# Post-norm transformer layer: the statistics of the first norm taken together, behind the last group of the output projection

**Trace summary.** How to read it: one execution, slowest core, us unless ns; L and a number is a source line. 1 busy time by engine, 2 the same in 40 slices (tenths; PEclk the granted TensorE clock), 3 DMA queues, 4 the chain that set the end, 5 groups by cost and what they waited for, 6 DMA issues and landing times.

```text
span 2867.3 us, 54685 instructions; the slowest of 8 cores (2848.4 to 2867.3 us)
## 1 busy us (share of the span) xinstructions
PE 2777.6 (97%) x21664; PEld 1124.9 (39%) x21664; DVE 1049.0 (37%) x1340; ACT 2307.8 (80%) x2237; POOL 717.0 (25%) x917
## 2 busy tenths in 40 slices
PE   6999999999998999999999999999999999999988
PEld 2444333333343334343443344433433343434343
DVE  3423333243333433443234333442244334432442
ACT  3322999999998999999999999999999999999410
POOL 0000000222232312251234123322333122512454
PEclk9999999999999999999999999999999999999999
DMA  9726998424463446444564457344634464445457
GB/s 286 258 96 149 158 164 155 140 100 137 148 222 125 166 145 208 181 168 142 164 210 140 155 189 238 137 144 136 230 137 166 151 221 163 166 134 167 139 168 239
DMA packets 119211, 483.35 MB, mean 169 GB/s; under 512 B 18096, under 2 KB 37680, under 8 KB 99120
## 3 DMA queue, kind: packets, MB, share of 16 engines
q0 software_dynamic: 67600, 240.21, 29.5%
q1 hardware_dynamic: 51360, 239.64, 24.2%
HBM read 453.60 MB, written 61.87 MB: 180 GB/s over the span
## 4 chain that ended last, share of the span: by engine, by line
PE 86%; issue 4%; DVE 4%; DMA 3%; ACT 2%; SPq 1%; POOL 0%; DVEq 0%; ACTq 0%; POOLq 0%
PE ps_od L429 35%; PE pf L369 16%; PE ps_s L400 15%; PE pf L368 10%; PE ps_od L427 3%; PE ps_s L299 3%; PE pf L316 2%; ACT es_sb L642 2%; PE ps_od L316 1%; DMA w_sb<-w_scr 1%; DMA h_sb<-x 1%; DVE dd_sb L786 1%; SPq L933 1%; DMA xst<-xt 1%; DMA xst<-wv 0%
## 5 line engine op out<-in xcount | busy, mean ns | idle before, releaser
L642 ACT ACTIVATE es_sb<-ps_s 128x1024 bf16<-128x1024 f32 x2048 | 2076.7, 1023 | 207.6 <-PE ps_s L400 95.5
L429 PE MATMUL ps_od<-es_sb,v_sb 64*128 64x512 bf16 x7008 | 1804.6, 378 | 0.0
L429 PEld LDWEIGHTS ps_od<-es_sb,v_sb 64*128 64x128 bf16 x7008 | 595.4, 94 | 652.4 <-PE ps_od L429 281.7
L400 PE MATMUL ps_s<-q_sb,k_sb 64*128 64x512 bf16 x4096 | 782.2, 378 | 31.3 <-ACT es_sb L642 11.8
L1068 POOL DMA_DIRECT2D w_sb<-w_scr x768 | 418.9, 547 | 1497.3 <-PE pf L369 1153.9
L369 PE MATMUL pf<-w_sb,hT_sb 64*128 64x512 bf16 x2824 | 725.0, 377 | 0.0
L369 PE MATMUL pf<-h1T_sb,w_sb 64*128 64x512 bf16 x2520 | 649.7, 378 | 0.0
L888 DVE TENSOR_SCALAR hT_sb<-pf,b_pp 128x512 bf16<-128x512 f32 x256 | 190.2, 743 | 522.1 <-PE pf L369 422.3
L400 PEld LDWEIGHTS ps_s<-q_sb,k_sb 64*128 64x128 bf16 x4096 | 200.7, 94 | 361.5 <-issue 109.5
L369 PEld LDWEIGHTS pf<-w_sb,hT_sb 64*128 64x128 bf16 x2824 | 261.9, 94 | 142.3 <-issue 1.0
L776 DVE COPY raw_sb<-ps_od 128x512 f32<-128x512 f32 x64 | 44.3, 692 | 726.5 <-PE ps_od L427 726.5
(11 more groups left out here) (72 smaller groups left out, 1554.0 us busy)
## 6 DMA issues: line engine op xcount, KB each, us to landing
w_sb<-w_scr POOLq DMA_DIRECT2D x768, 256.0 KB, 4.2
v_sb<-v_scr SPq DMA_DIRECT2D x64, 1536.0 KB, 7.7
k_sb<-k_scr SPq DMA_DIRECT2D x56, 1024.0 KB, 10.9
xst<-xt SPq DMA_DIRECT2D x16, 1024.0 KB, 12.9
w_scr<-w POOLq DMA_DIRECT2D x32, 512.0 KB, 11.8
h_sb<-x SPq DMA_DIRECT2D x32, 512.0 KB, 15.2
y<-h_sb SPq DMA_DIRECT2D x32, 512.0 KB, 10.3
v_scr<-vst POOLq DMA_DIRECT2D x8, 1536.0 KB, 7.2
```

Source lines behind the costliest of these rows:

```text
L400: m = e.matmul(ps_s[g % 2][:, hh * 512:(hh + 1) * 512], k_sb[p % 2][hh * 64:(hh + 1) * 64, kc * 128:(kc + 1) * 128], q_sb[hh * 64:(hh + 1) ...
L429: m = e.matmul(ps_od[hh][:], vals, probs, start=(kc == 0 and part == "lo"), stop=(kc == 31 and part == "hi"), tile_position=(r.start, 0))
L642: e.activation(es_sb[g % NES][:], ps_s[g % 2][:], AF.Exp, scale=SCALE,).wait_op(pe_s, g + 1, "sem-ge").then_inc(act_exp, 1)
```

**Starting point.**

| what | value |
|---|---|
| time, median of 3 runs | 2865.84 us (2861.24 to 3074.87) |
| the profiled execution's own time; its span, slowest core | 2868.86 us; 2867.3 us |
| spans of the 8 cores | 2848.4 to 2867.3 us |
| TensorE (PE) busy | 2777.6 us (97%) |
| ScalarE (ACT) busy | 2307.8 us (80%) |
| VectorE (DVE) busy | 1049.0 us (37%) |
| GpSimd (POOL) busy | 717.0 us (25%) |
| chain that ended last | PE 86%, issue 4%, DVE 4%, DMA 3%, ACT 2% |
| statistics, L801, 128 of them | 88.9 us, 694 ns each |
| aggregates, L805, 64 of them | 13.4 us, 209 ns each |

**Task.**

```python
def _L0_attn_ref(x, Wq, bq, Wk, bk, Wv, bv, Wo, bo):
    q = _split_heads(x @ Wq + bq, h)
    k = _split_heads(x @ Wk + bk, h)
    v = _split_heads(x @ Wv + bv, h)
    pattern = jnp.einsum('bhid,bhjd->bhij', k, q) * scale
    prob = jax.nn.softmax(pattern, axis=-2)
    out = jnp.einsum('bhis,bhid->bhsd', prob, v)
    concat = out.transpose(0, 2, 1, 3).reshape(b, s, h * dv)
    return concat @ Wo + bo

def _L0_ffn_ref(x, w1, b1, w2, b2):
    h = jax.nn.gelu(jnp.einsum('bse,eh->bsh', x, w1) + b1, approximate=False)
    return jnp.einsum('bsh,he->bse', h, w2) + b2

x = _layernorm(x + _L0_attn_ref(x, ...), axis=-1)
x = _layernorm(x + _L0_ffn_ref(x, ...), axis=-1)
```

**Change tried.** In `dve_post` the two statistics of each 128 tokens, which stood behind each eviction of a Wo group, and their aggregate are moved behind the last of the eight evictions, all in one stretch. The reciprocal deviations on ScalarE (`act_post`), the applies on VectorE, and the first two residuals on GpSimd (`gp_post`, from steps 19 and 22 to 24 and 31) are placed later. No operation is added or taken out.

```diff
         def act_post(e, pq):
             l = 0
             for tp in range(2):
-                while l < due(32 * (tp + 1)) + 4:
+                while l < due(U_D) + 5 + 2 * tp:
                     yield
                     l += 1
                 act_rstd(e, pq, 0, tp)
...
                     e.wait_ge(gp_bo, 4 * pq + tt + 1)
                     e.tensor_tensor(h[tt][:, cols], pf[gi % 2][:], h[tt][:, cols],
                                     ALU.add).then_inc(dve_fill, 1)
-                    e.wait_ge(dve_fill, n + 1)
+            for tt in range(4):
+                while l < due(U_D) + 2 + tt:
+                    yield
+                    l += 1
+                e.wait_ge(dve_fill, group(pq, 2 * tt + 1) + 1)
+                for half in range(2):
                     dve_stats(e, pq, 0, tt, half)
                 nst += 2
                 e.wait_ge(dve_st, nst)
                 dve_mean_var(e, pq, 0, tt)
             for tt in range(2):
-                while l < due(U_D) + 2 + tt:
+                while l < due(U_D) + 8 + 2 * tt:
                     yield
                     l += 1
                 dve_apply(e, pq, 0, tt)
...
                 for tt in range(4):
-                    if l == (19, 22, 36, 39)[tt]:
+                    if l == (24, 31, 36, 39)[tt]:
                         gp_residual(e, pq, tt)
```

**Forecast.** TensorE, busy for 97% of the span, was taken to bound the kernel. The terms, 6 us at the end of Wo and 4 us in the tail, summed to 10 us (0.35%), giving 2856 us, range 2846 to 2866.

**After the run.** New time over old: 0.9952, so close to no change.

The changed kernel takes 2858.05 us (median), the kernel before 2870.69 us in the same comparison. The ratio is 0.9952, with a 95% interval of 0.9936 to 0.9969: 0.48% faster, about 13.8 us of 2870.69, by the interval 8.9 to 18.4 us. (The two medians count some runs in a slower state of the chip, which the ratio leaves out.) The profiled execution of the changed kernel took 2854.37 us; the spans of its cores are 2838.5 to 2852.8 us, against 2848.4 to 2867.3 us before.

The account below looks back on a forecast made before the run.

Parts of the forecast that it names:

- the waits: End of Wo in woven blocks: about 1.0 of some 1.7 us of each TensorE wait for L861 goes, 6 us over six.
- the tail: Tail: with residuals at steps 24 and 31, that quarter's remaining loads are issued ahead of them, giving 3 to 4 us.
- 1.03 us off each wait: Ahead of the seventh Wo eviction: the sixth group's statistics and aggregate, 1510.25 to about 1511.28, are taken out of the way.
- What stayed: VectorE at the end of Wo in woven blocks: the pair's copies, reciprocals and products stay.
- What was added lies off the path: VectorE: eight statistics and four aggregates, about 6.4 us in one stretch, run while it has no group to evict.
- The other side: Residual at step 31 holds back FFN's first weights 6.1 us in all eight blocks: 49 us more, about 2905 us.
- its two terms: The shorter waits for L861 at the end of Wo, 6 us, and the shorter tail, 3 to 4 us.

**Why the prediction was right.**

**The main cause.** The kernel became 0.48% faster (ratio 0.9952) because two waits of TensorE became shorter. The first is in the woven blocks, where the rest of a block's layer runs inside the attention of the next. In six of them VectorE's seventh eviction of Wo (L861) came late, behind the normalisation of a finished pair of heads; the sixth group's statistic and aggregate stood ahead of that and made it later. Without them TensorE's waits for these evictions fell from 10.3 to 3.3 us on the slowest core, and about as much on all eight. With that one statistic and aggregate moved alone, the waits fell to 4.5 us and the kernel's ratio was 0.9970. The second is in the tail, which runs alone after the last block's attention. There GpSimd's first residual held back weights that TensorE ran out of; with the residuals' new places alone the tail was 4.2 us shorter (154.4 to 150.2 us, medians of the cores) and the ratio 0.9966.

**The sum.** The forecast was 6 us for the waits and 3 to 4 us for the tail, 10 us in all and 2856 us. The traces give 7.0 and 3.9 us, 10.9 us; the timing gives 13.8 us with an interval of 8.9 to 18.4. That the 2858.05 us came within 2 us of the forecast is partly luck: the gain was larger than forecast, and the kernel before stood at 2870.69 instead of 2865.84 us. The forecast took 1.03 us off each wait, from the start of the statistic to the end of the aggregate (0.69 + 0.21 us of work and the pauses around them). The seventh eviction in fact follows the sixth by 1.12 us less (7.71 to 6.59 us), since a pause ahead of the statistic went too: VectorE had waited there for its own eviction to end.

**What stayed.** The forecast left the pair's copies, reciprocals and products in place, and so the waits do not vanish: 3.3 us over six blocks remain. From the pair's first copy to the seventh eviction, with the sixth among them, VectorE still needs 7.8 us, 3.37 us of that in the reciprocals.

**What was added lies off the path.** Eight statistics and four aggregates in one stretch took 6.1 us (1509.66 to 1515.72), while VectorE had no group to evict; it was then idle for 5.5 us until ScalarE's result came. TensorE gives back little: in the woven blocks it now waits twice for the normalised tokens, 0.9 us in all and the same on every core, where before it did not. The stretch of statistics does not bring these waits by itself: they are gone on every core with the residuals alone put back, and they are absent too with the residuals alone moved. At the first of them two of VectorE's applies, beside residuals of GpSimd, took 2.08 and 2.23 us, where in the next block the same two took 0.8 us each; why is open:

```profile
942.20 2.08 DVE L814 TENSOR_SCALAR h1b_sb<-h_sb,mv_sb,rs_sb 128x1024 bf16<-128x1024 f32 x1
944.80 2.23 DVE L814 TENSOR_SCALAR h1b_sb<-h_sb,mv_sb,rs_sb 128x1024 bf16<-128x1024 f32 x1
```

**The other side.** The forecast named as the strongest way to a slower kernel that the second residual, moved to step 31, holds back the FFN's first weights by 6.1 us in every block. It did not: with the residuals' places alone, TensorE waited for weights in the woven steps after the first 900 us only once, on one core of eight (3.1 us), and there, as in the first 900 us, GpSimd was held up by another job than the residual (last section).

**What the forecast did not see** is that its two terms hang together. It priced them as independent. The statistics, applies and ScalarE's operations moved without the residuals lengthen the tail by 4.9 us (154.4 to 159.3 us), because the apply comes later and GpSimd, which issues the weights in order, waits 3.22 us for it before it even begins the residual. Moving the residuals is what keeps the first gain as well as what brings the second.

**The short bar of a load.** The Trainium skill, "Perfetto Trace Analysis", section "DMA Instruction — SWDGE (GPSIMD)", says that the profiled end of a DMA that GpSimd issues is the end of making its descriptors, not the arrival of the data. This case agrees as far as it can show it: such a load shows as 0.54 us on GpSimd, and the profile's list of DMA issues gives 4.2 us from issue to landing. So the short bar does not show how urgent a load is; in the tail before, the residual ahead of the next loads delayed them by its whole 6.2 us.

**What to carry to other kernels.**

Where several jobs stand in one engine's program order, look for the one whose result another engine waits for, and move out of its way only what stands ahead of it on that engine: 0.9 us of work in each block, moved past one eviction, was worth most of what moving eight statistics was. On an engine that both computes and issues loads, as GpSimd does here, every computation delays the loads behind it (6.2 us by a residual), and so does the time that it spends waiting to begin (3.22 us more); when its input moves, its place must move too. A term of 4 to 7 us in 2860 is read from the trace's waits and stretches on all cores, since the timing alone cannot tell it from its neighbours.

**What the runs showed that was not expected.**

In the first 900 us the TensorE of some cores waits for FFN weights, once or twice: on three of eight cores before (3.0 to 7.1 us), on five with the change (4.8 to 7.2 us), on none for more than 2.8 us with the residuals put back or with only ScalarE's operations moved. It makes the slowest core's span vary by as much as either term of the change is worth. The traces show how it comes about, here on the slowest core of the changed kernel:

```profile
843.36 2.34 POOL L1088 TENSOR_TENSOR h_sb<-h_sb,bo_bc 128x1024 f32<-128x1024 f32 x1 [10.43 <-DMA h_sb<-x]
...
854.24 3.72 POOL L1073 DMA_DIRECT2D w_sb<-w_scr  x7
```

```profile
861.13 0.61 PE L400 MATMUL ps_s<-q_sb,k_sb 64*128 64x512 bf16 x2 [5.57 <-DMA w_sb<-w_scr]
```

GpSimd waits 10.43 us for the tokens of a block to arrive, then adds the bias of Wo to them in four pieces, with only three weight loads in between; the residuals of this stretch lie far off, at 609 to 650 and from 924 us on. On the 15 cores of the six profiled kernels where TensorE waited 3.0 us or more, GpSimd had stood idle for 9.42 to 10.96 us ahead of this addition; on the other 33 it was at most 9.40 us. The few later waits of this kind, up to 7.2 us, also follow such an addition. The change touches neither the load of the tokens nor the addition; why the load takes longer on some cores is open, and no run moved it.
